# A Macaron block (experts, RWKV attention, experts) on eight cores: loads, order and the split of expert sums rearranged

## Chip, cores and metric

One Trainium2 chip, all 8 of its cores, one launch. Each core works alone on one of the 8 batch entries; nothing is exchanged between cores. The time is device microseconds of the slowest core.

## What is computed

Each core has x of 1024 tokens by 128 features, all in float32. Three blocks follow each other, each with a residual and each behind a layernorm:

```
x = x + 0.5 * ffn(layernorm(x))     # f = 0
x = x + attn(layernorm(x))
x = x + 0.5 * ffn(layernorm(x))     # f = 1
ffn:  scores = x @ gate_w + gate_b ; comb = the 2 best of 8 scores, 0 elsewhere
      out = sum over 8 experts e of comb[:, e] * (relu(x @ w1[e] + b1[e]) @ w2[e] + b2[e])
attn: k, v, r from mixes of x and x shifted by one token (r behind a sigmoid)
      a = e1*a + e2*v ; b = e1*b + e2   (a scan over the tokens, e1 and e2 are exps of k)
      out = ((a / b) * r) @ Wo + bo
```

## The kernel before, in words

The 1024 tokens are cut into 4 units (UNIT = 256 tokens, two tiles of 128). A unit passes through all three blocks, and units follow each other like a pipeline; only the scan ties a unit to the one before. The experts are taken in pairs. Pair j has the number 16·f + 4·u + p (block f, unit u, pair p), so the last unit of the first block has pairs 12 to 15, and the last block's units have 16 to 19, 20 to 23, 24 to 27 and 28 to 31.

ORDER is one text of all steps. Each engine walks through it (`walk`) and issues the steps that are its own, in that order and waiting on semaphores; so an engine is a strict queue, and a step that waits holds up all steps behind it on that engine. The names used below:

- `stat`, `mom`, `rstd`, `neg`, `norm`: layernorm (DVE, DVE, POOL, DVE, and ACT or DVE); the suffix is 0, L (attention) or 1. `yT0`, `yT1`, `y2T` turn the result on PE; `hi` (ACT) and `lo` (DVE) split it into two rounded parts. Unit u is behind the dot: `lo1.2` is the low part of unit 2 in the last block.
- `score` (PE), `sc`, `best`, `comb` (DVE): the gate. `cs` (POOL), `cT` (PE), `cC` (ACT), `bias` (PE), `xb` (DVE): the weighted b2, added to the residual.
- `up.j` (PE, 6 matmuls), `relu.j` (ACT, 2 instructions), `down.j` (PE, 8 matmul records): the experts of pair j. Their results are then weighted and added in one of two ways. `sum.j` does it on DVE, with 4 instructions (2 experts, 2 tiles) of line 788. Pairs whose experts stand in SCALED go the other way: `wa.j` (4 instructions of ACT, line 544) scales, `fold.j` and `join.j` (POOL, lines 481 and 500) add, and `xb` picks the result up on DVE. SCALED holds whole pairs here: 5, 8, 9, 12, 13, 16, 20 and 24.
- `y2`, `diff`, `mix_k/v/r`, `kv`, `dec`, `ev`, `scanB`, `scanA`, `sgE/sgL/sgX`, `r`, `lnB`, `rcp`, `wkv` or `wkvP`, `wkvr`, `o`, `x2`: attention, up to its residual `x2`.

`up` writes into 3 banks in turn, `down` into 2, so `down.j` waits until the sum or the scaling of the pair two before has read its bank. The banks of the gate (SM), of turning (TR) and of attention (AT) are each handed on in ORDER's order. FILL and BUSY put matmuls of ident by ident without a result (`keep_busy`, line 869) ahead of PE's waits: 10 at the start and 9 in FILL. Loads go out at the start, in the order of SYNC_LOADS on SyncE's queue and of ACT_LOADS on ScalarE's, where the activation table is loaded behind the first.

Of the kernel before, what the change touches and what calls it, by code (L numbers as in the profile page):

```python
# [51 lines left out]
y2.0 down.9 relu.12 diff.0 mix_k.0 down.7 wa.9 mix_v.0 mix_r.0 kv.0 sum.7 sgE.0 fold.9 sgL.0 score0.3 dec.0 up.13
x1b.1 statL.1 sc0.3 join.9 up.15 best0.3 comb0.3 relu.13 cT0.2 momL.1 down.12 negL.1 rstdL.1 scanB.0 relu.15 down.10
ev.0 cC0.2 wa.12 scanA.0 cs0.3 bias0.2 up.14 xb0.2 normL.1 fold.12 sum.10 down.11 sgX.0 join.12 lnB.0 r.0 relu.14
sum.11 y2T.1 down.13 rcp.0 y2.1 wkv.0 down.15 diffP.1 wkvr.0 wa.13 mix_v.1 o.0 mix_k.1 fold.13 x2.0 kv.1 stat1.0
join.13 cT0.3 mom1.0 down.14 dec.1 neg1.0 mix_r.1 rstd1.0 statL.2 momL.2 sgE.1 negL.2 ev.1 rstdL.2 cC0.3 scanB.1
norm1.0 bias0.3 xb0.3 sgL.1 yT1.0 scanA.1 hi1.0 x1b.2 normL.2 lo1.0 sum.14 up.16 lnB.1 rcp.1 y2T.2 score1.0 sgX.1
sum.15 wkvP.1 relu.16 up.17 y2.2 up.18 sc1.0 x1b.3 relu.17 statL.3 down.16 diffP.2 momL.3 relu.18 best1.0 comb1.0
rstdL.3 mix_k.2 r.1 wa.16 mix_r.2 down.17 wkvr.1 negL.3 cs1.0 mix_v.2 sgE.2 o.1 normL.3 fold.16 cT1.0 kv.2 x2.1
cC1.0 join.16 stat1.1 sgL.2 bias1.0 up.19 mom1.1 dec.2 xb1.0 rstd1.1 neg1.1 sum.17 y2T.3 down.18 relu.19 ev.2  # L60
scanB.2 y2.3 down.19 norm1.1 scanA.2 sgX.2 diffP.3 sum.18 yT1.1 r.2 hi1.1 lnB.2 lo1.1 rcp.2 mix_r.3 up.22 wkvP.2
# [18 lines left out]
def macaron_kernel(nc, x, packed, w1, w2, b2, att_w, out):  # L80
# [52 lines left out]
    with ExitStack() as ctx:  # L133
# [236 lines left out]

        def rstd_ready(k, u):
# [3 lines left out]
            return rstd_made[k], [n for s, n in order if s == f"rstd{k}" and (k, n) not in RSTD_ON_ACT].index(u) + 1  # L375

        def normed(k, u):
            return (normed_act[k] if (k, u) in NORM_ON_ACT else normed_dve[k]), norm_count(k, u)

        def norm_count(k, u):  # L380
            mine = [n for s, n in order if s == f"norm{k}" and ((k, n) in NORM_ON_ACT) == ((k, u) in NORM_ON_ACT)]
            return mine.index(u) + 1

# [46 lines left out]
        def _(pool):  # L430
# [88 lines left out]

            walk({"rstd0": rsqrt("0"), "rstdL": rsqrt("L"), "rstd1": rsqrt("1"), "shift0": shift_only("0"), "shiftL": shift_only("L"), "shift1": shift_only("1"), "x1b": add_bo, "zero": zero_split,  # L520
                  "cs0": split_weights(0), "cs1": split_weights(1), "fold": fold_pair, "join": join_pair, "diffP": difference, "wkvP": divide})
# [504 lines left out]
```

## Time and profile before

| | |
|---|---|
| time, median of 3 runs | 94.88 us (93.71 to 95.18) |
| time of the profiled execution | 94.83 us |
| its span on the slowest core (core 3) | 93.0 us |
| busy: PE, DVE, ACT, POOL | 82.6, 70.4, 61.9, 37.9 us |
| spans of cores 0 to 7 | 92.2, 90.5, 91.4, 93.0, 90.0, 90.0, 92.7, 92.6 us |
| x of unit 0 first read on DVE, cores 0 to 7 | 4.5, 4.9, 3.8, 5.2, 4.2, 4.4, 5.0, 4.8 us |
| core 3: first sum begins, last sum ends | 19.64 us, 90.98 us |

The span is from the first to the last instruction of a core. The time of the execution has 1.8 us more around it. Busy time of PE is that of its matmuls with their ends modelled, so 89% busy isn't 89% of its peak. Instruction times overlap a little where an engine pipelines them. A timeline merges equal neighbours: "1.14 ... x4" is four instructions in 1.14 us together.

### The profile page before, as it was taken

To read this page: it belongs to the slowest core of one execution; us is meant where nothing else is said; L and a number is where in the kernel's file an instruction comes from. 1 tells how busy PE (TensorE), PEld (TensorE's weight loads), DVE (VectorE), ACT (ScalarE), POOL (GpSimd) and SP (SyncE) were. 2 spreads that over 40 slices of the span, in tenths; PEclk is the share of its full clock that TensorE was granted. 3 is DMA by queue.
4 is the path that set the end of the run, shared out by engine and by line. 5 is a ranking of instruction groups with operands and counts; after the bars stand their busy time and mean duration, and the time that the engine had idled before them with its cause. 6 is when DMAs were issued, how large, how long until landed. Compare 5 with 4: busy or idle time off the path is not lost. (4 is left out here: it accounts for less than half of the span.)

```text
span 93.0 us, 2059 instructions; the slowest of 8 cores (90.0 to 93.0 us)
## 1 busy us (share of the span) xinstructions
PE 82.6 (89%) x598; PEld 76.9 (83%) x598; DVE 70.4 (76%) x286; ACT 61.9 (67%) x174; POOL 37.9 (41%) x90
## 2 busy tenths in 40 slices
...
DMA packets 3323, 2.62 MB, mean 28 GB/s; under 512 B 320, under 2 KB 2800, under 8 KB 3312
## 3 DMA queue, kind: packets, MB, share of 16 engines
...
q10 hardware_dynamic: 896, 0.52, 2.4%
...
q14 instruction: 6, 0.05, 0.2%
HBM read 1.96 MB, written 0.52 MB: 27 GB/s over the span
## 5 line engine op out<-in xcount | busy, mean ns | idle before, releaser
L957 PE MATMUL O<-w_f,H 128*128 128x128 f32 x252 | 33.8, 281 | 1.2 <-DVE OUT L788 0.5
L582 ACT ACTIVATE H<-Z,pack 128x256 f32<-128x256 f32 x64 | 26.1, 481 | 11.3 <-PE Z L934 11.1
L957 PEld LDWEIGHTS O<-w_f,H 128*128 128x128 f32 x252 | 30.8, 194 | 2.8 <-DVE OUT L788 1.3
L930 PE MATMUL Z<-y_hi,w_hi 128*128 128x256 f32 x64 | 20.5, 320 | 0.0
L934 PE MATMUL Z<-y_lo,w_hi 128*128 128x256 f32 x64 | 19.0, 296 | 0.3 <-DVE y_lo L716 0.2
L931 PE MATMUL Z<-y_hi,w_lo 128*128 128x256 f32 x64 | 18.7, 292 | 0.0
L934 PEld LDWEIGHTS Z<-y_lo,w_hi 128*128 128x128 f32 x64 | 12.8, 201 | 0.7 <-DVE y_lo L716 0.7
L930 PEld LDWEIGHTS Z<-y_hi,w_hi 128*128 128x128 f32 x64 | 12.9, 202 | 0.4 <-ACT y_hi L567 0.3
L788 DVE SCALAR_TENSOR_TENSOR OUT<-O,comb,OUT 128x128 f32<-128x128 f32 x42 | 12.6, 343 | 0.7
L931 PEld LDWEIGHTS Z<-y_hi,w_lo 128*128 128x128 f32 x64 | 12.9, 202 | 0.0
L788 DVE SCALAR_TENSOR_TENSOR X<-O,comb,X 128x128 f32<-128x128 f32 x36 | 10.3, 343 | 1.2 <-DVE X L788 0.5
L544 ACT ACTIVATE S<-O,comb 128x128 f32<-128x128 f32 x32 | 9.2, 376 | 2.7 <-issue 1.8
L869 PE MATMUL O<-ident 128*128 128x128 f32 x22 | 5.8, 433 | 3.4 <-DVE st L683 1.7
L473 POOL CAST comb_split<-comb 128x32 fp32r<-128x32 f32 x8 | 1.7, 209 | 16.7 <-DVE comb L751 16.7
L869 PEld LDWEIGHTS O<-ident 128*128 128x128 f32 x22 | 4.9, 314 | 3.9 <-DMA X<-x 2.0
L481 POOL TENSOR_TENSOR fold<-S 128x256 f32<-128x256 f32 x8 | 6.1, 758 | 4.9 <-ACT S L544 4.8
L683 DVE BATCH_NORM_STATS2 st<-X 128x6 f32<-128x128 f32 x16 | 3.8, 280 | 4.5 <-DMA X<-x 4.4
L567 ACT ACTIVATE y_hi<-TR 128x256 fp32r<-128x256 f32 x8 | 3.1, 389 | 5.0 <-PE TR L892 4.9
L454 POOL TENSOR_TENSOR rstd<-var_eps,minus_half 128x2 f32<-128x2 f32 x8 | 5.8, 723 | 0.7
L452 POOL TENSOR_SCALAR var_eps<-mv 128x2 f32<-128x2 f32 x8 | 1.8, 220 | 10.4 <-DVE mv L692 10.4
L716 DVE TENSOR_TENSOR y_lo<-TR,y_hi 128x256 fp32r<-128x256 f32 x8 | 3.3, 414 | 2.7 <-ACT y_hi L567 2.7
L500 POOL TENSOR_TENSOR XA<-X,fold 128x256 f32<-128x256 f32 x6 | 4.4, 730 | 0.5
...
## 6 DMA issues: line engine op xcount, KB each, us to landing
...
X<-x SPq DMA_DIRECT2D x2, 128.0 KB, 6.3
X<-x ACTq DMA_DIRECT2D x2, 128.0 KB, 7.9
...
w_f<-w ACTq DMA_DIRECT2D x1, 128.0 KB, 4.3
w_f<-w SPq DMA_DIRECT2D x1, 128.0 KB, 6.4
pack<-packed ACTq DMA_DIRECT2D x1, 78.5 KB, 6.6
```

The lines of the kernel that those rows point to most:

```text
L454: nc.gpsimd.tensor_tensor(rstd[k][:, here(u)], var_eps[k][:, here(u)], minus_half[:], ALU.pow).then_inc(rstd_made[k], 1)
L481: nc.gpsimd.tensor_tensor(fold[:, n % S_RING], S[:, n % S_RING, 0:UNIT], S[:, n % S_RING, UNIT:2 * UNIT], ALU.add).then_inc(fold_made, 1)
L500: nc.gpsimd.tensor_tensor(flat(XA[f][:, here(u)]), flat(onto[:, here(u)]), part, ALU.add).then_inc(join_made, 1)
L544: last = nc.scalar.activation(S[:, n % S_RING, at:at + P], o_bank(j)[:, at:at + P], ACT.Copy, scale=comb[f][:, u * TILES + c, e:e + 1])
L582: last = nc.scalar.activation(h_slot(j)[:, toks(k)], z_bank(j)[:, toks(k)], ACT.Relu, bias=b1_col[:, e:e + 1])
L683: last = nc.vector.bn_stats(st[k][:, n], LN[k][:, n])
L788: nc.vector.scalar_tensor_tensor(out=dst[:, t], in0=out_bank(j, c)[:, k * UNIT + c * P:k * UNIT + (c + 1) * P], scalar=comb[f][:, t, e:e + ...
L869: nc.tensor.matmul(bank[:, 0:P], ident[:], ident[:], start=True, stop=True)
L930: nc.tensor.matmul(z, w1_hi[:, e], y_hi[f][:, toks(u)], start=True, stop=False)
L931: nc.tensor.matmul(z, w1_lo[:, e], y_hi[f][:, toks(u)], start=False, stop=False)
L934: last = nc.tensor.matmul(z, w1_hi[:, e], y_lo[f][:, toks(u)], start=False, stop=True)
L957: last = nc.tensor.matmul(out_bank(j, c)[:, at:at + P], h_slot(j)[:, at:at + P], w2_f[:, PAIR * p + k], start=True, stop=True)
```

## The change

SYNC_LOADS and ACT_LOADS are rewritten: the first pair of w1 moves from ScalarE's queue to SyncE's, behind x of unit 0; x of unit 2 moves there too; w2 comes as one transfer; the table load is ahead of all ScalarE loads (LOADS_FIRST = 0). Pairs 13 and 24 leave SCALED, so that their `wa`, `fold` and `join` are gone and `sum.13` and `sum.24` are new on DVE. ORDER is rewritten throughout; the numbers of steps of all other kinds stay. FILL has 13 matmuls at six places instead of 9 at five. The diff also adds ways to put norm and xb on POOL, with lists that are empty, so these steps issue nothing.

```diff
-FILL = {'up.2': 2, 'yT1.0': 1, 'up.16': 3, 'down.19': 1, 'up.22': 2}
+FILL = {'up.3': 2, 'o.0': 2, 'r.1': 4, 'yT1.1': 1, 'up.20': 2, 'down.26': 2}
-SYNC_LOADS = ('x.0', 'w1.11', 'w1.23', 'w2.01', 'w2.23', 'x.3', 'att')
-ACT_LOADS = ('w1.00', 'pack', 'x.1', 'x.2', 'b2')
+SYNC_LOADS = ('x.0', 'w1.00', 'w1.11', 'w1.23', 'w2.03', 'x.2', 'x.3', 'att')
+ACT_LOADS = ('pack', 'x.1', 'b2')
+LOADS_FIRST = 0
-SCALED = (((), (2, 3), (0, 1, 2, 3), (0, 1, 2, 3)), ((0, 1), (0, 1), (0, 1), ()))
+SCALED = (((), (2, 3), (0, 1, 2, 3), (0, 1)), ((0, 1), (0, 1), (), ()))
+NORM_ON_POOL = []
+BIAS_ON_POOL = []
 ORDER = """
-zero.0 zero.1 stat0.0 mom0.0 rstd0.0 w1hi.0 norm0.0 vectors.0 yT0.0 gatew.0 w1lo.0 hi0.0 lo0.0 w1hi.1 up.0 w1lo.1
-score0.0 stat0.1 relu.0 up.1 mom0.1 sc0.0 rstd0.1 w1hi.2 best0.0 w1hi.3 w1lo.2 relu.1 comb0.0 up.2 neg0.1 w1lo.3
-cs0.0 norm0.1 stat0.2 down.0 mom0.2 relu.2 stat0.3 rstd0.2 neg0.2 yT0.1 mom0.3 down.1 hi0.1 b2hi.0 rstd0.3 norm0.2
-cT0.0 b2lo.0 up.3 lo0.1 cC0.0 up.7 norm0.3 relu.3 bias0.0 up.5 relu.7 xb0.0 sum.0 up.4 score0.1 relu.4 sum.1 down.2
...
-score1.1 dec.3 mom1.2 down.20 rstd1.2 sc1.1 best1.1 comb1.1 down.21 neg1.2 ev.3 wa.20 cs1.1 scanB.3 up.23 scanA.3
-norm1.2 down.22 fold.20 lnB.3 yT1.2 rcp.3 cT1.1 join.20 r.3 hi1.2 cC1.1 lo1.2 relu.23 wkvP.3 bias1.1 up.24 xb1.1
-wkvr.3 score1.2 sum.21 relu.24 up.25 up.27 sc1.2 relu.25 sum.22 o.3 relu.27 down.23 best1.2 x2.3 comb1.2 down.24
-stat1.3 cs1.2 mom1.3 sum.23 rstd1.3 cT1.2 up.26 wa.24 store.1 down.25 norm1.3 cC1.2 relu.26 fold.24 yT1.3 bias1.2
-hi1.3 down.26 join.24 lo1.3 xb1.2 up.30 sum.25 score1.3 relu.30 up.28 sc1.3 best1.3 up.29 relu.28 comb1.3 sum.26
-cs1.3 down.27 relu.29 cT1.3 down.28 sum.27 cC1.3 bias1.3 xb1.3 store.2 down.29 sum.28 up.31 sum.29 down.30 relu.31
...
+zero.0 zero.1 stat0.0 mom0.0 gatew.0 rstd0.0 norm0.0 vectors.0 w1hi.0 yT0.0 w1lo.0 hi0.0 lo0.0 w1hi.1 up.0 w1lo.1
+score0.0 stat0.1 relu.0 up.1 mom0.1 sc0.0 rstd0.1 w1hi.3 relu.1 w1lo.3 best0.0 neg0.1 up.3 comb0.0 w1hi.2 norm0.1
+cs0.0 w1lo.2 down.0 stat0.2 b2hi.0 stat0.3 relu.3 yT0.1 down.1 mom0.3 b2lo.0 rstd0.3 hi0.1 mom0.2 lo0.1 cT0.0 up.2
+neg0.2 cC0.0 rstd0.2 norm0.3 bias0.0 up.6 relu.2 xb0.0 sum.0 score0.1 norm0.2 up.4 sc0.1 down.2 relu.4 best0.1 sum.1
...
+relu.14 momL.2 comb0.3 up.15 rstdL.2 wkv.0 wa.12 mix_r.1 wkvr.0 mix_v.1 relu.15 cs0.3 o.0 mix_k.1 negL.2 fold.12
+cT0.3 x2.0 sgE.1 kv.1 cC0.3 stat1.0 sgL.1 join.12 bias0.3 mom1.0 sgX.1 down.15 neg1.0 dec.1 rstd1.0 xb0.3 sum.13
+ev.1 norm1.0 scanB.1 r.1 scanA.1 yT1.0 lnB.1 down.14 hi1.0 rcp.1 lo1.0 normL.2 wkvP.1 up.16 sum.14 up.19 relu.16
...
+mix_v.2 cs1.0 wa.16 mix_k.2 up.18 x2.1 kv.2 stat1.1 relu.18 fold.16 mom1.1 neg1.1 rstd1.1 momL.3 dec.2 down.18
+negL.3 mix_r.2 down.17 join.16 norm1.1 ev.2 cT1.0 scanB.2 rstdL.3 cC1.0 sgE.2 yT1.1 scanA.2 bias1.0 hi1.1 sgL.2
+lo1.1 normL.3 xb1.0 up.20 sum.17 sgX.2 score1.1 lnB.2 y2T.3 rcp.2 r.2 sc1.1 relu.20 sum.18 up.21 wkvP.2 y2.3 up.22
+relu.21 wkvr.2 diffP.3 best1.1 down.20 comb1.1 relu.22 mix_k.3 cs1.1 mix_v.3 o.2 wa.20 kv.3 x2.2 mix_r.3 down.19
+stat1.2 fold.20 dec.3 mom1.2 neg1.2 cT1.1 join.20 up.23 sum.19 rstd1.2 cC1.1 sgE.3 bias1.1 ev.3 down.21 sgL.3
+store.0 xb1.1 sgX.3 scanB.3 down.22 norm1.2 sum.21 relu.23 yT1.2 r.3 scanA.3 hi1.2 down.23 lnB.3 lo1.2 rcp.3 sum.22
+score1.2 wkvP.3 up.24 sc1.2 up.25 wkvr.3 relu.24 best1.2 comb1.2 o.3 relu.25 cs1.2 up.26 x2.3 stat1.3 cT1.2 down.24
+cC1.2 mom1.3 relu.26 sum.23 rstd1.3 bias1.2 up.27 xb1.2 store.1 down.25 norm1.3 relu.27 sum.24 yT1.3 hi1.3 down.26
+lo1.3 sum.25 score1.3 up.29 sc1.3 best1.3 up.28 comb1.3 relu.29 sum.26 cs1.3 up.30 relu.28 down.27 relu.30 cT1.3
...
@@ def _(act):
-            load(act, ACT_LOADS[0])
+            for what in ACT_LOADS[:LOADS_FIRST]:
+                load(act, what)
             nc.scalar.preload_act_table_set("natural_log_exp_and_others")
-            for what in ACT_LOADS[1:]:
+            for what in ACT_LOADS[LOADS_FIRST:]:
                 load(act, what)
```

## Rows read from the trace of the kernel before

**Rows 1.** The page: busy us of each engine, share of the span, instructions.

```profile
PE 82.6 (89%) x598; PEld 76.9 (83%) x598; DVE 70.4 (76%) x286; ACT 61.9 (67%) x174; POOL 37.9 (41%) x90
```

**Rows 2.** Cores: span and mean granted clock.

```profile
core 3: 93.0 us, clock 1.000
core 4: 90.0 us, clock 1.000
core 6: 92.7 us, clock 1.000
```

**Rows 3.** Timeline of PE, core 3: start us, us, engine, line, operation.

```profile
12.05 0.41 PE L930 MATMUL Z<-y_hi,w_hi 128*128 128x256 f32 x1
17.67 0.28 PE L930 MATMUL Z<-y_hi,w_hi 128*128 128x256 f32 x1
```

**Rows 4.** Timeline of PE, core 4.

```profile
9.89 0.28 PE L930 MATMUL Z<-y_hi,w_hi 128*128 128x256 f32 x1
```

**Rows 5.** A stretch of core 3: length, busy PE, PEld, DVE, ACT, POOL, then clock, DMA.

```profile
80.00:91.00 11.00, 9.18 (x74) 8.41 (x72) 9.95 (x39) 3.53 (x9) 0.43 (x2) 1.00 0.05 13
```

**Rows 6.** Timeline of DVE, core 3, its idle places; brackets: idle before, releaser.

```profile
17.24 0.42 DVE L672 TENSOR_TENSOR b_split<-b_f,b_split 16x256 fp32r<-16x256 f32 x1 [2.58 <-ACT b_split L532]
21.28 2.36 DVE L788 SCALAR_TENSOR_TENSOR X<-O,comb,X 128x128 f32<-128x128 f32 x8 [0.52 <-DVE X L788]
56.10 0.42 DVE L840 TENSOR_TENSOR X<-TR,X1B 128x256 f32<-128x256 f32 x1 [0.40 <-PE TR L983]
57.80 0.42 DVE L762 TENSOR_TENSOR XB<-SM,XA 128x256 f32<-128x256 f32 x1 [0.36 <-POOL XA L500]
71.14 0.42 DVE L716 TENSOR_TENSOR y_lo<-TR,y_hi 128x256 fp32r<-128x256 f32 x1 [1.36 <-ACT y_hi L567]
71.89 0.42 DVE L762 TENSOR_TENSOR XB<-SM,XA 128x256 f32<-128x256 f32 x1 [0.32 <-PE SM L942]
79.84 0.42 DVE L716 TENSOR_TENSOR y_lo<-TR,y_hi 128x256 fp32r<-128x256 f32 x1 [1.01 <-ACT y_hi L567]
```

**Rows 7.** Timeline of DVE, core 3: work of known steps.

```profile
18.03 0.59 DVE L708 TENSOR_SCALAR Y<-X,mv,rstd 128x128 f32<-128x128 f32 x2
75.06 0.41 DVE L840 TENSOR_TENSOR X<-TR,X1B 128x256 f32<-128x256 f32 x1
77.72 1.11 DVE L708 TENSOR_SCALAR Y<-X,mv,rstd 128x128 f32<-128x128 f32 x2
82.85 2.60 DVE L788 SCALAR_TENSOR_TENSOR OUT<-O,comb,OUT 128x128 f32<-128x128 f32 x8
```

**Rows 8.** Timeline of ACT, core 3, around 70 us.

```profile
68.11 1.14 ACT L544 ACTIVATE S<-O,comb 128x128 f32<-128x128 f32 x4
```

**Rows 9.** Timeline of POOL, core 3.

```profile
78.02 0.73 POOL L481 TENSOR_TENSOR fold<-S 128x256 f32<-128x256 f32 x1 [0.38 <-ACT S L544]
```

**Rows 10.** DMA issues of core 3: size, us from issue to landing.

```profile
w_f<-w ACTq DMA_DIRECT2D x1, 128.0 KB, 4.3
X<-x SPq DMA_DIRECT2D x1, 128.0 KB, 4.5
w_f<-w SPq DMA_DIRECT2D x1, 128.0 KB, 6.4
pack<-packed ACTq DMA_DIRECT2D x1, 78.5 KB, 6.6
```

**Rows 11.** Timeline of core 3, start of ScalarE's queue, and its first wide steps.

```profile
1.20 1.28 ACT L526 ACT_TABLE_LOAD   x1 [1.20 <-PEq L1018]
1.23 0.46 ACTq L401 DMA_DIRECT2D pack<-packed  x1
8.64 0.38 ACT L567 ACTIVATE y_hi<-TR 128x256 fp32r<-128x256 f32 x1 [3.18 <-PE TR L892]
```

**Rows 12.** Timeline of PE, core 3: matmuls without a result.

```profile
48.84 0.83 PE L869 MATMUL Z<-ident 128*128 128x128 f32 x6
```

More of the change, by code:

```diff
@@ L52 @@
[L52 to L61, printed above, removed]
@@ new lines @@
+neg0.2 cC0.0 rstd0.2 norm0.3 bias0.0 up.6 relu.2 xb0.0 sum.0 score0.1 norm0.2 up.4 sc0.1 down.2 relu.4 best0.1 sum.1
+up.5 relu.6 sum.2 down.3 relu.5 yT0.2 comb0.1 up.7 sum.3 hi0.2 cs0.1 down.5 relu.7 lo0.2 x1b.0 statL.0 up.8 momL.0
+score0.2 rstdL.0 relu.8 up.10 sc0.2 wa.5 normL.0 down.8 best0.2 comb0.2 up.9 fold.5 wa.8 yT0.3 cs0.2 cT0.1 down.4
+join.5 cC0.1 hi0.3 relu.10 lo0.3 bias0.1 fold.8 down.6 xb0.1 relu.9 join.8 sum.4 up.11 y2T.0 sum.6 down.9 y2.0
+relu.11 up.12 diff.0 wa.9 mix_v.0 down.7 mix_k.0 relu.12 mix_r.0 cT0.2 kv.0 fold.9 sum.7 cC0.2 sgE.0 join.9 bias0.2
@@ new lines @@
+down.10 dec.0 statL.1 x1b.1 xb0.2 down.11 momL.1 sum.10 rstdL.1 sgL.0 up.13 sgX.0 ev.0 down.12 negL.1 sum.11 relu.13
+score0.3 normL.1 scanB.0 down.13 scanA.0 lnB.0 y2T.1 rcp.0 up.14 x1b.2 sc0.3 y2.1 statL.2 r.0 diffP.1 best0.3
+relu.14 momL.2 comb0.3 up.15 rstdL.2 wkv.0 wa.12 mix_r.1 wkvr.0 mix_v.1 relu.15 cs0.3 o.0 mix_k.1 negL.2 fold.12
+cT0.3 x2.0 sgE.1 kv.1 cC0.3 stat1.0 sgL.1 join.12 bias0.3 mom1.0 sgX.1 down.15 neg1.0 dec.1 rstd1.0 xb0.3 sum.13
+ev.1 norm1.0 scanB.1 r.1 scanA.1 yT1.0 lnB.1 down.14 hi1.0 rcp.1 lo1.0 normL.2 wkvP.1 up.16 sum.14 up.19 relu.16
@@ new lines @@
+sum.15 y2T.2 relu.19 score1.0 up.17 sc1.0 y2.2 x1b.3 wkvr.1 down.16 best1.0 relu.17 diffP.2 statL.3 comb1.0 o.1
+mix_v.2 cs1.0 wa.16 mix_k.2 up.18 x2.1 kv.2 stat1.1 relu.18 fold.16 mom1.1 neg1.1 rstd1.1 momL.3 dec.2 down.18
+negL.3 mix_r.2 down.17 join.16 norm1.1 ev.2 cT1.0 scanB.2 rstdL.3 cC1.0 sgE.2 yT1.1 scanA.2 bias1.0 hi1.1 sgL.2
+lo1.1 normL.3 xb1.0 up.20 sum.17 sgX.2 score1.1 lnB.2 y2T.3 rcp.2 r.2 sc1.1 relu.20 sum.18 up.21 wkvP.2 y2.3 up.22
+relu.21 wkvr.2 diffP.3 best1.1 down.20 comb1.1 relu.22 mix_k.3 cs1.1 mix_v.3 o.2 wa.20 kv.3 x2.2 mix_r.3 down.19
@@ L70 @@
+down.28 sum.27 cC1.3 bias1.3 xb1.3 store.2 down.29 sum.28 up.31 sum.29 down.30 relu.31 sum.30 down.31 sum.31 store.3
 """
@@ L191, in macaron_kernel @@
         XB = [sb(f"XB{f}", [P, TT, P]) for f in range(2)]
+        bias_sb = [sb(f"bias_sb{f}", [P, TT, P]) for f in range(2)]
         H = sb("H", [P, H_RING, PAIR * UNIT])
@@ L269, in macaron_kernel @@
         join_made = sem("join_made")
+        bias_copied = [sem(f"bias_copied{f}") for f in range(2)]
+        xb_pool_made = [sem(f"xb_pool_made{f}") for f in range(2)]
         sum_step = [sem(f"sum_step{f}") for f in range(2)]
@@ L368, in freed @@
             by = EMPTIES[bank_name][before]
+            if by in ("xb0", "xb1"):
+                f = int(by[2])
+                return (bias_copied[f], nth(f"xbC{f}", k)) if (f, k) in BIAS_ON_POOL else with_bias(f, k)
             return EMPTIED_BY[by], nth(by, k)
@@ L375, in rstd_ready, with norm_engine, with_bias @@
             return rstd_made[k], [n for s, n in order if s == f"rstd{k}" and (k, n) not in RSTD_ON_ACT].index(u) + 1
+        def norm_engine(k, u):
+            return "act" if (k, u) in NORM_ON_ACT else "pool" if (k, u) in NORM_ON_POOL else "dve"
         def normed(k, u):
[L378 to L382, printed above, removed]
+            by = norm_engine(k, u)
+            mine = [n for s, n in order if s == f"norm{k}" and norm_engine(k, n) == by]
+            return {"act": normed_act, "pool": normed_pool, "dve": normed_dve}[by][k], mine.index(u) + 1
+        def with_bias(f, u):
+            mine = [n for s, n in order if s == f"xb{f}" and ((f, n) in BIAS_ON_POOL) == ((f, u) in BIAS_ON_POOL)]
+            return (xb_pool_made if (f, u) in BIAS_ON_POOL else xb_made)[f], mine.index(u) + 1
         def walk(steps):
@@ L500, in join_pair, with add_bias, step, norm @@
                 nc.gpsimd.tensor_tensor(flat(XA[f][:, here(u)]), flat(onto[:, here(u)]), part, ALU.add).then_inc(join_made, 1)
+            def add_bias(f):
+                def step(u):
+                    if (f, u) not in BIAS_ON_POOL:
+                        return
+                    onto = (X0, X2)[f]
+                    if joined(f, u):
+                        onto = XA[f]
+                        pool.wait_ge(join_made, nth("join", joined(f, u)[-1]))
+                    elif f == 0:
+                        pool.wait_ge(x_in[u], 16)
+                    else:
+                        pool.wait_ge(x2_made, nth("x2", u))
+                    pool.wait_ge(bias_copied[f], nth(f"xbC{f}", u))
+                    nc.gpsimd.tensor_tensor(flat(XB[f][:, here(u)]), flat(bias_sb[f][:, here(u)]), flat(onto[:, here(u)]), ALU.add).then_inc(xb_pool_made[f], 1)
+                return step
+            def norm(k):
+                def step(u):
+                    if (k, u) in NORM_ON_POOL:
+                        pool.wait_ge(*rstd_ready(k, u))
+                        for n in tiles(u):
+                            last = nc.gpsimd.tensor_scalar(Y[k][:, n], LN[k][:, n], mv[k][:, n, 0:1], rstd[k][:, n:n + 1],
+                                                           ALU.subtract, ALU.mult)
+                        last.then_inc(normed_pool[k], 1)
+                return step
             def add_bo(u):
@@ L518, in divide @@
                 nc.gpsimd.tensor_tensor(wkv[:, toks(u)], A_[:, toks(u)], rcp[:, toks(u)], ALU.mult).then_inc(wkv_made, 1)
[L520 removed]
+            walk({"rstd0": rsqrt("0"), "rstdL": rsqrt("L"), "rstd1": rsqrt("1"), "shift0": shift_only("0"), "shiftL": shift_only("L"), "shift1": shift_only("1"), "x1b": add_bo, "xb0": add_bias(0), "xb1": add_bias(1),
+                  "norm0": norm("0"), "normL": norm("L"), "norm1": norm("1"), "zero": zero_split,
                   "cs0": split_weights(0), "cs1": split_weights(1), "fold": fold_pair, "join": join_pair, "diffP": difference, "wkvP": divide})
```

19 lines of the change are left out of this document (10 added, 9 removed).

## The prediction, made before the changed kernel was run

> **What bounds the kernel now.** I read the page first: PE is busy for 82.6 us and DVE for 70.4 [rows 1]. PE's figure misleads. A pair costs it about 1.6 us (the up and down spacing in its timeline), the 32 pairs some 52 us, and everything else some 18, against 82 us from its first useful matmul to the end; so PE has room for small changes. The timeline of DVE tells more. From its first sum at 19.64 to `x2.3` at 75.06 [rows 7] it stands idle for only about 3.9 us in pieces that a row shows, and from 82.85 to the end at 90.98 it works through sums almost without a pause, the first 8 instructions in 2.60 us [rows 7]. The stretches agree: DVE has 9.95 of 11 us at 80 to 91, ACT 3.53 [rows 5], in which small gaps between dependent sums make up the rest. So DVE sets the end, and the question is how its queue changes: its work, and the places where it waits. Five such places are in [rows 6], and what is behind each is in the other engines' timelines.
>
> The view of the cores gives a second fact. Core 3 spans 93.0 us and core 4 only 90.0 [rows 2], with the same work. In core 3 an `up` matmul still takes 0.41 us at 12 us and 0.28 from 17 on [rows 3]; in core 4 it takes 0.28 at 9.89 [rows 4]. So the array of core 3 runs at 1.2 GHz for some 5 to 6 us longer, though the granted figure says 1.000 in both [rows 2]. With x of unit 0 read at 5.2 us there and at 4.2 in core 4, this makes the 3 us. The metric is the slowest core, and as five of the eight timelines are of the slow kind, that core will nearly always be one of them.
>
> **Two more pairs on DVE: +2.4 us.** `sum.13` and `sum.24` are 4 instructions each. Eight take 2.60 us [rows 7], with start-to-start of a pair between 1.15 and 1.25; I take 2.4. Both fall where DVE is full, so nothing hides them by itself. What leaves ACT (two times 1.14 us [rows 8]) and POOL (two folds and two joins of 0.73 [rows 9]) is worth only what it does to DVE's waits, below.
>
> **Opening, up to the first sum: -0.55 us.** Before, DVE waits 2.58 us for the rounded b2 and issues `lo0.1` behind it [rows 6]; both `up.3` and `up.7` stand ahead of `bias0.0` on PE. After, `b2lo.0` is ahead of `hi0.1`'s result, and one `up` (0.7 us) fewer stands ahead of `bias0.0`. `cC0.0` ends at about 18.1, so the first sum can start at about 19.1 instead of 19.64. Bounds: 0 (`cC0.0` later, as ACT now has `relu.3` and `b2hi.0` ahead of it) to -1.1.
>
> **Loads: 0.** x of unit 0 landed 4.5 us after its issue beside w1's first pair at 4.3; the second transfers of both queues took 6.4 and 6.6 [rows 10]. Pack is issued beside the table load, not behind it [rows 11], so it goes out 0.48 us earlier and as first of its queue; it should land near 5. If it still took 6.6 us it would land at 7.35, and `gatew.0`, now ahead of `norm0.0` on DVE, would hold that (7.25 before) and all that hangs on it back by up to 0.5 us. The first pair of w1 becomes second on SP's queue: 1.21 + 6.4 = 7.6, and 0.42 for `w1hi.0`, which stands ahead of `hi0.0` on ACT; `hi0.0` started at 8.64 [rows 11], so 0.6 us is to spare. The other transfers land by about 12 us in both and their users come later; w2 in one piece of 512 KB delays `down.0` (14.8 us) only if it lands 3 us later than its halves. x.0 itself still has one other transfer beside it, 78.5 KB instead of 128. Its landing bounds the gain: the cores of this same run read it at 3.8 to 5.2 us (the table), so between -1.4 and +0.5, and I take 0, as the row nearest (one transfer at the head of each queue) is the present one.
>
> The Trainium skill (DMA: Bandwidth & Descriptors, "Issuing engines are not separate DMA queues") says that transfers of all issuing engines end on the same 16 engines and interleave there. By that rule nothing is won for x.0 by moving w1 to the other queue while pack takes its place, and the sum is the same 0; by the idea of an x that travels alone it would be up to -1.4.
>
> **The wait at `lo1.2`: -1.5 us.** Before, DVE idles 1.36 us for `y_hi` and 0.32 for the bias [rows 6]. Behind this is ACT's queue: `wa.20` with 1.14 us [rows 8], then `norm1.2`, `lnB.3`, `rcp.3`, `hi1.2`. After, `wa.20` is issued earlier and `lnB.3`, `rcp.3` stand behind `hi1.2`; on DVE `sum.19` and `sum.21` are moved ahead of `lo1.2`. Counted from `comb1.1`: DVE has about 7.1 us of work before `lo1.2`, ACT 6.3 before `hi1.2` ends. The wait should go nearly whole. Bounds 0 to -1.7.
>
> **Three smaller waits: -1.3.** `sum.2` 0.52, `x2.1` 0.40 and `xb1.0` 0.36 [rows 6]. The first gets `sc0.1` and `best0.1` in front, the second two more steps behind `wkvr.1`, and the third goes behind `lo1.1`. Bounds 0 to -1.3.
>
> **The last `lo`: -1.0, and its norm: -0.5.** DVE idled 1.01 us before `lo1.3` [rows 6]; `sum.24` now fills this. `norm1.3` took 1.11 us against 0.59 for the same two instructions elsewhere [rows 7], beside a fold of POOL [rows 9] that is gone. As a check: from `x2.3` to the end were 15.9 us; with `comb1.2` moved ahead (0.4) and `xb1.2` before `norm1.3` it comes to 15.4 after.
>
> **New waits: +1.0.** `xb0.2` now follows `statL.1` directly and needs `cC0.2` behind `wa.9` and two relus of ACT: 0.3. `lo1.0` follows `scanB.1` and `scanA.1` (1.4 us) with `xb0.3` no longer between, while `norm1.0`, `lnB.1` and `hi1.0` need 1.7 on ACT, and on PE four matmuls without a result stand before `r.1`: 6 records are 0.83 us [rows 12], so these are 8 records and 1.0 us. 0.4. `lo1.1` lost the sum ahead of it: 0.3. Bounds 0 to 2.5. The other matmuls without a result stand where PE waits and I cost them at nothing; uncovered, the remaining nine are about 2 us of PE.
>
> **Allowance: +0.3** for waits that appear in a fuller DVE queue at places I can't read from here.
>
> **Sum**: 2.4 - 0.55 - 1.5 - 1.3 - 1.5 + 1.0 + 0.3 = -1.15. The profiled execution took 94.83 us (span 93.0 and 1.8 around it), 0.05 from the median; so 93.7 us.
>
> **Rivals.**
> (a) The waits move instead of going. DVE was idle 3.9 us in 55 us, with three engines that feed each other; if the new order keeps this share, only the opening, the last `lo` and its norm remain as gains: 2.4 - 0.55 - 1.5 = +0.35, 95.2 us. For it: two of the removed waits have a new neighbour of the same kind. Against: the `lo1.2` wait had one clear cause.
> (b) DVE is the limit and the two pairs come on top. Place: DVE from `sum.13` on. If `hi1.2` and `hi1.3` are as late as before in spite of the new order, because the steps ahead of them (`sum.13`, `x2.2`) are later themselves, the 1.5 and the 1.0 stay, and the price is the whole 2.4: 97.2 us, slower. It decides once less than 0.5 us of the waits of [rows 6] is won back net.
> (c) The start gets better than I think: all cores at 2.4 GHz by 10 us, as core 4 is, or x.0 at 3.8 us. That is worth 1.4 to 2.1 us (core 4 and core 6 differ by 2.7 [rows 2], of which x.0 is 0.8), so 91.9. For it: the first matmuls hang on x.0, pack and w1, which all move. Against: all eight cores have to be of the early kind, and BUSY is unchanged.
>
> The Trainium skill (TensorE: Matmul & The Clock Gate, Part 1) says that activity releases a throttle which is on by default and that the moment varies between runs. That would make (c) partly a matter of luck per core, and the slowest of eight cores the unlucky one. The trace agrees: it has an early and a late kind [rows 2 to 4].
>
> **Chances.** The forecast 0.40 (its own range 92.6 to 94.7), (a) 0.24, (b) 0.18, (c) 0.18. A change under about 2% (1.9 us) can't be told from none here, which puts the limits at 93.0 and 96.8. Faster by over 2%: nearly all of (c) and a good third of the forecast, 0.31. Slower: most of (b), 0.16. Within: 0.53. The range 91.9 to 96.4 takes in (a) and (c) and half of the way to (b).
>
> **What would show it.** Right: no idle over 0.5 us before `lo1.2` and `lo1.3`; `norm1.3` back at 0.6; DVE busy for about 72 us; the first sum near 19.1; x.0 landing as before. Wrong: DVE idle in total as large as before with new names (a); `x2.3` past 76 us (b); cores all near 90 or less (c). The step I trust least is the 1.0 for new waits.

## The result

The changed kernel takes 95.07 us (median of 12 runs, 94.70 to 96.20) and the kernel before 94.73 (12 runs, 93.71 to 95.38). The ratio is 1.0076, with a 95% interval of 1.0045 to 1.0107: slower by 0.8%, inside the 2% that one would call no change, but not the 1.2% gain that was forecast. The profiled execution took 94.99 us against 94.83. Ratios here and below are formed without the slow executions (in which one die ran over 1% longer at a lower clock, or which took over 1.5% more than the fastest of the same kernel), so they can differ a little from the quotients of the medians.

The busy row of the changed kernel's page; line numbers are those of the changed file, in which 788 has become 843, 957 is 1012 and 869 is 924:

```profile
PE 81.8 (88%) x606; PEld 76.8 (82%) x606; DVE 71.5 (77%) x294; ACT 60.4 (65%) x166; POOL 35.6 (38%) x86
```

Its cores, by span and granted clock, of which core 6 is the slowest:

```profile
core 2: 90.5 us, clock 0.994
core 6: 93.2 us, clock 0.995
```

DVE has 1.1 us more to do than in [rows 1] and ACT 1.5 less. To see where the time went I cut each core's timeline of DVE at four points: the first read of x of unit 0, the first sum, `x2.3`, and the start of the last two sums. For core 6 of the changed kernel these are:

```profile
4.47 0.49 DVE L736 BATCH_NORM_STATS2 st<-X 128x6 f32<-128x128 f32 x2 [3.61 <-DMA X<-x]
17.64 0.61 DVE L843 SCALAR_TENSOR_TENSOR X<-O,comb,XB 128x128 f32<-128x128 f32 x2 [0.15 <-DVE XB L817]
74.32 0.43 DVE L895 TENSOR_TENSOR X<-TR,X1B 128x256 f32<-128x256 f32 x1 [0.36 <-PE TR L1038]
90.52 0.73 DVE L843 SCALAR_TENSOR_TENSOR OUT<-AT,comb,OUT 128x128 f32<-128x128 f32 x2
```

With the same cuts in all eight cores of both kernels ("early" cores have their array at 2.4 GHz by 10 us, as `up` matmuls of 0.28 instead of 0.41 us show, "late" ones by 13 to 17):

| us | before | after |
|---|---|---|
| x of unit 0 first read, mean of 8 cores | 4.61 | 3.84 |
| opening: from there to the first sum, early cores | 12.3 to 12.5 | 11.3 to 12.3 |
| the same, late cores | 14.3 to 14.5 | 13.2 (core 6) |
| middle: first sum to `x2.3`, all cores | 55.4 | 56.6 to 56.7 |
| tail: `x2.3` to the last two sums, all cores | 15.2 | 16.2 |

From core 3 of before to core 6 of after: x -0.75, opening -1.25, middle +1.26, tail +1.01, in all +0.27 us. The start won 2.0 us and the rest lost a little more. The middle and the tail are the same within 0.05 us in every core of either kernel, so one profile measures them well.

How busy the engines were in the middle and the tail, in core 3 of before and then in core 6 of after (columns as in [rows 5]):

```profile
19.64:75.06 55.42, 52.49 (x404) 48.67 (x403) 48.34 (x187) 46.27 (x135) 27.66 (x54) 1.00 0.02 4
75.06:90.25 15.19, 13.87 (x111) 12.77 (x110) 12.97 (x54) 6.29 (x18) 3.25 (x8) 1.00 0.07 19
```

```profile
17.64:74.32 56.68, 52.88 (x415) 49.65 (x415) 48.92 (x195) 46.46 (x133) 26.79 (x54) 1.00 0.01 4
74.32:90.52 16.20, 13.94 (x114) 12.95 (x112) 13.34 (x53) 6.08 (x17) 1.61 (x5) 1.00 0.06 18
```

DVE is busy for 0.6 and 0.4 us more in them, and idle for 0.7 and 0.6 us more. So of the 2.3 us lost, 1.0 is work and 1.3 is waiting.

DVE's idle places in core 6 of the changed kernel (all those over 0.4 us from the first sum on; brackets as in [rows 6]):

```profile
24.60 0.17 DVE L781 SCALAR_TENSOR_TENSOR sc_part<-SM,half_bias 128x16 f32<-128x16 f32 x1 [0.44 <-PE SM L962]
28.22 0.43 DVE L769 TENSOR_TENSOR y_lo<-TR,y_hi 128x256 fp32r<-128x256 f32 x1 [1.65 <-ACT y_hi L614]
44.96 0.42 DVE L817 TENSOR_TENSOR XB<-SM,XA 128x256 f32<-128x256 f32 x1 [0.85 <-PE SM L997]
49.39 0.42 DVE L769 TENSOR_TENSOR y_lo<-TR,y_hi 128x256 fp32r<-128x256 f32 x1 [1.02 <-ACT y_hi L614]
75.78 0.25 DVE L745 BATCH_NORM_AGGREGATE mv<-st 128x2 f32<-128x6 f32 x2 [0.52 <-DVE st L736]
81.23 0.17 DVE L781 SCALAR_TENSOR_TENSOR sc_part<-SM,half_bias 128x16 f32<-128x16 f32 x1 [0.57 <-PE SM L962]
84.33 1.38 DVE L843 SCALAR_TENSOR_TENSOR OUT<-O,comb,OUT 128x128 f32<-128x128 f32 x4 [0.89 <-PE O L1012]
```

The waits of 0.52, 0.40, 0.36, 1.36, 0.32 and 1.01 us of [rows 6] are all gone, as forecast. New ones stand at `sc0.2`, `lo0.3`, `xb0.3`, `lo1.0`, `mom1.3`, `sc1.3` and `sum.27`. (What `mom1.3` waits for is not known: `stat1.3` on the same engine had ended 0.5 us before.) Three causes can be read from the other engines' timelines. For `xb0.3` and `lo1.0`, POOL and PE:

```profile
42.71 0.20 POOL L477 TENSOR_TENSOR shift_L<-neg_mean_L,rstd_L 128x2 f32<-128x2 f32 x1 [1.11 <-DVE neg_mean_L L752]
42.85 0.21 POOL L492 CAST comb_split<-comb 128x32 fp32r<-128x32 f32 x1
43.51 0.30 PE L971 MATMUL SM<-ident,comb_split 128*128 128x128 f32 x1 [0.98 <-POOL comb_split L494]
47.12 1.16 PE L924 MATMUL AT<-ident 128*128 128x128 f32 x8 [1.38 <-DVE ev L874]
48.12 0.60 PE L1031 MATMUL AT<-mixed_r,att_T 128*128 128x256 f32 x2
48.55 0.38 PE L947 MATMUL TR<-ident,Y 128*128 128x128 f32 x2
```

`cs0.3` (line 492) stands in POOL's queue behind the shift of `rstdL.2`, and this waits for `negL.2`, which the new order has put behind `mix_k.1` on DVE. `cT0.3` is late by it, and `kv.1` and `bias0.3` stand behind `cT0.3` on PE. Then the four matmuls without a result before `r.1` begin only when the bank AT is free (`ev.1`), and hold `r.1` and `yT1.0` back by 1.0 us. In the tail, PE:

```profile
79.24 0.71 PE L924 MATMUL O<-ident 128*128 128x128 f32 x4 [0.50 <-DVE OUT L843]
79.79 1.06 PE L1012 MATMUL O<-w_f,H 128*128 128x128 f32 x8
```

`down.26` needs the bank that pair 24 leaves. Before, ACT read it with `wa.24`; now `sum.24` in DVE's full queue does. The matmuls without a result wait for that bank too and come on top, and `score1.3` is late.

### The profile page after: what moved, and what is told of

The parts are those of the page before. It is cut to its first block, busy times and chain, and to the rows that moved or that the text cites. A ratio compares the mean times of both kernels' runs of the same rounds, so it can differ in the third digit from the quotient of the medians.

```text
span 93.2 us, 2066 instructions; the slowest of 8 cores (90.5 to 93.2 us)
## 1 busy us (share of the span) xinstructions
PE 81.8 (88%) x606; PEld 76.8 (82%) x606; DVE 71.5 (77%) x294; ACT 60.4 (65%) x166; POOL 35.6 (38%) x86
## 4 chain that ended last, share of the span: by engine, by line
DVE 39%; PE 33%; issue 8%; POOL 7%; ACT 5%; DMA 4%; DVEq 0%; POOLq 0%
DVE X L843 13%; DVE OUT L843 10%; PE O L1012 9%; PE Z L985 4%; DMA X<-x 4%; PE Z L989 3%; PE Z L986 3%; PE O L924 3%; POOL rstd_L L473 3%; DVE XB L817 2%; DVE st L736 2%; DVE st_L L736 2%; PE TR L947 1%; PE AT L924 1%; POOL var_eps_L L471 1%
## 5 line engine op out<-in xcount | busy, mean ns | idle before, releaser
L635 ACT ACTIVATE H<-Z,pack 128x256 f32<-128x256 f32 x64 | 26.1, 479 | 14.1 <-PE Z L989 14.1
L985 PE MATMUL Z<-y_hi,w_hi 128*128 128x256 f32 x64 | 21.3, 332 | 0.0
L843 DVE SCALAR_TENSOR_TENSOR OUT<-O,comb,OUT 128x128 f32<-128x128 f32 x46 | 13.7, 344 | 1.4 <-PE O L1012 0.9
L843 DVE SCALAR_TENSOR_TENSOR X<-O,comb,X 128x128 f32<-128x128 f32 x40 | 11.4, 343 | 0.4
L591 ACT ACTIVATE S<-O,comb 128x128 f32<-128x128 f32 x24 | 6.9, 370 | 0.8 <-DVE comb L804 0.5
L500 POOL TENSOR_TENSOR fold<-S 128x256 f32<-128x256 f32 x6 | 4.6, 762 | 5.4 <-ACT S L591 5.4
L563 POOL TENSOR_TENSOR wkv<-A_,rcp 128x256 f32<-128x256 f32 x3 | 2.2, 737 | 8.7 <-ACT rcp L664 5.6
## 6 DMA issues: line engine op xcount, KB each, us to landing
pack<-packed ACTq DMA_DIRECT2D x1, 78.5 KB, 3.5
```

The source lines that it names most:

```text
L500: nc.gpsimd.tensor_tensor(fold[:, n % S_RING], S[:, n % S_RING, 0:UNIT], S[:, n % S_RING, UNIT:2 * UNIT], ALU.add).then_inc(fold_made, 1)
L591: last = nc.scalar.activation(S[:, n % S_RING, at:at + P], o_bank(j)[:, at:at + P], ACT.Copy, scale=comb[f][:, u * TILES + c, e:e + 1])
L635: last = nc.scalar.activation(h_slot(j)[:, toks(k)], z_bank(j)[:, toks(k)], ACT.Relu, bias=b1_col[:, e:e + 1])
L843: nc.vector.scalar_tensor_tensor(out=dst[:, t], in0=out_bank(j, c)[:, k * UNIT + c * P:k * UNIT + (c + 1) * P], scalar=comb[f][:, t, e:e + ...
L985: nc.tensor.matmul(z, w1_hi[:, e], y_hi[f][:, toks(u)], start=True, stop=False)
```

## The experiments

All are edits of the changed kernel, but for 1, 11 and 12, which start from the one before. The ratio is to the kernel before, run on the same chip. Order edits are shown as the step and its new place.

**1. New loads alone.**

```diff
-SYNC_LOADS = ('x.0', 'w1.11', 'w1.23', 'w2.01', 'w2.23', 'x.3', 'att')
-ACT_LOADS = ('w1.00', 'pack', 'x.1', 'x.2', 'b2')
+SYNC_LOADS = ('x.0', 'w1.00', 'w1.11', 'w1.23', 'w2.03', 'x.2', 'x.3', 'att')
+ACT_LOADS = ('pack', 'x.1', 'b2')
...
-            load(act, ACT_LOADS[0])
```

> The kernel before with only the new loads and the table load in front; its order, pairs and FILL are kept. Theory (the loads brought the early x, the new order lost it again): x of unit 0 is first read near 3.8 us instead of 4.7 (mean of cores), the middle (first sum to x2.3) stays 55.4 us and the tail (x2.3 to the start of the last sums) 15.2, and the time falls by 0.9 us to a ratio near 0.99. Rival (an early x is paid for by a late first pair of w1): first sum unchanged, ratio 1.00.

Measured: 93.45 us, ratio 0.9865 (0.9820 to 0.9909). x first read at 3.57 to 4.13 us, mean 3.85; middle 55.4, tail 15.2. One core of it:

```profile
3.84 0.49 DVE L682 BATCH_NORM_STATS2 st<-X 128x6 f32<-128x128 f32 x2 [2.98 <-DMA X<-x]
```

The theory held, and the gain is 1.3%, or 1.2 us. The earlier x explains 0.8 of it; the opening of the late cores, 13.9 to 14.1 us instead of 14.3 to 14.5, can explain the rest.

**2. The changed kernel with the old loads**, the reverse of the diff above.

> The changed kernel with the loads of before, and one load ahead of the table load. Theory: x of unit 0 is read near 4.7 us again, middle 56.7 and tail 16.2 stay, and the time is 0.9 us above the changed kernel, ratio to before near 1.018. Rival (the loads did nothing, the early x is chance): as the changed kernel, 1.008.

Measured: 96.76 us, ratio 1.0184 (1.0119 to 1.0249). x at 3.88 to 5.58 us, mean 4.55; middle 56.6 to 56.7, tail 16.2. So from both sides the loads are worth 1.0 to 1.4%, and the new order with its pairs and FILL, its better opening included, costs 1.8%. The loads also go with fewer late cores: with the old ones (before and this run) 9 of 16 cores have an opening of over 13 us, with the new ones (all the other profiles) 23 of 96. Which of the moved loads does this wasn't tested.

**3. Pair 24 back on ACT.**

```diff
-(((), (2, 3), (0, 1, 2, 3), (0, 1)), ((0, 1), (0, 1), (), ()))
+(((), (2, 3), (0, 1, 2, 3), (0, 1)), ((0, 1), (0, 1), (0, 1), ()))
-sum.24
+wa.24 behind relu.26, fold.24 behind norm1.3, join.24 behind down.26, xb1.2 behind lo1.3
```

> The changed kernel with pair 24 back on ACT and POOL (wa, fold, join), xb1.2 behind lo1.3 again. Theory (the tail is longer because down.26 waits for sum.24 on DVE to empty its bank, and PE is then late for score1.3 and down.27): PE's wait at down.26 and DVE's waits of 0.57 and 0.89 us shrink, tail from 16.2 to about 15.2, ratio near 0.998. Rival (the tail's length is DVE's work, the order of up.29, up.28, up.30 ahead of down.27 is what delays sum.27): the wait of 0.89 stays, tail 15.7 or more.

Measured: 94.72 us, ratio 1.0009 (0.9973 to 1.0044); tail 15.65, middle unchanged. DVE and PE (the last line), in the timeline of core 0:

```profile
76.63 0.43 DVE L769 TENSOR_TENSOR y_lo<-TR,y_hi 128x256 fp32r<-128x256 f32 x1 [1.01 <-ACT y_hi L614]
81.19 1.38 DVE L843 SCALAR_TENSOR_TENSOR OUT<-O,comb,OUT 128x128 f32<-128x128 f32 x4 [0.43 <-PE O L1012]
76.01 0.61 PE L924 MATMUL O<-ident 128*128 128x128 f32 x4
```

PE no longer waits at `down.26`; the wait at `sc1.3` is gone and that at `sum.27` halved, while the old wait at `lo1.3` is back at its 1.01. Moving this pair to DVE cost 0.55 us of the tail's 1.0. The tail came between the two expectations: pair 24 was part of it, and not all. Whether by its bank or by its work on DVE is read from experiment 9.

**4. `negL.2` early**: behind `comb0.3` instead of behind `mix_k.1`.

> The changed kernel with negL.2 moved from behind mix_k.1 to right behind comb0.3 on DVE. Theory (cs0.3 stands behind the shift of rstdL.2 in POOL's queue and that waits for negL.2, so cT0.3, kv.1, dec.1 and ev.1 are all late): POOL's wait of 1.11 us and PE's of 0.98 go, DVE's waits at xb0.3 (0.85) and lo1.0 (1.02) shrink by 0.8 to 1.3 together, middle 55.4 to 55.9, ratio near 0.998. Rival (join.12 or the fills before r.1 are next in line): middle shrinks by less than 0.3.

Measured: 94.67 us, ratio 1.0032 (1.0001 to 1.0062); middle 56.27. POOL doesn't wait for the mean any more and `cs0.3` follows the shift; `xb0.3` on DVE doesn't wait. But `lo1.0` still does:

```profile
43.01 0.42 DVE L817 TENSOR_TENSOR XB<-SM,XA 128x256 f32<-128x256 f32 x1
47.43 0.42 DVE L769 TENSOR_TENSOR y_lo<-TR,y_hi 128x256 fp32r<-128x256 f32 x1 [1.02 <-ACT y_hi L614]
```

So the wait of 0.85 was worth 0.38. As much again went into `neg1.0` on DVE, which took 0.50 us instead of 0.17 because it now ran beside a join on POOL (more on that at the end). The 1.02 has another cause.

**5. FILL empty.**

```diff
-FILL = {'up.3': 2, 'o.0': 2, 'r.1': 4, 'yT1.1': 1, 'up.20': 2, 'down.26': 2}
+FILL = {}
```

> The changed kernel with FILL empty (the 13 matmuls without a result behind the start are gone, BUSY stays). Theory (the four before r.1 lie on PE's path to yT1.0 and lo1.0, the two before down.26 on the path to score1.3 and down.27): DVE's wait of 1.02 at lo1.0 goes, middle about 55.7; DVE's waits in the tail fall by 0.3 to 0.5 together, tail 15.8; nothing drops to 1.2 GHz again. Rival (they stand in PE's waits and cost nothing, or keep the array at 2.4 GHz): middle 56.7, or longer with up matmuls of 0.41 us in it.

Measured: 93.42 us, ratio 0.9926 (0.9885 to 0.9966); middle 55.75 to 55.80, tail 15.73. In core 0 `lo1.0` follows the scan at once:

```profile
44.83 0.73 DVE L883 TENSOR_TENSOR_SCAN A_<-e,A_,ev 128x256 f32<-128x256 f32 x1
45.68 0.42 DVE L769 TENSOR_TENSOR y_lo<-TR,y_hi 128x256 fp32r<-128x256 f32 x1
80.16 1.38 DVE L843 SCALAR_TENSOR_TENSOR OUT<-O,comb,OUT 128x128 f32<-128x128 f32 x4 [0.89 <-PE O L1012]
```

The matmuls without a result cost 0.87 us in the middle and 0.47 in the tail: 1.34 us, more than the 0.27 by which the changed kernel's slowest core is longer.

**6. The turn of unit 3 early**: `yT0.3` behind `up.10` (ahead of `down.8` and `up.9`), `hi0.3` ahead of `wa.5`.

> The changed kernel with yT0.3 moved ahead of down.8 and up.9 on PE, and hi0.3 ahead of wa.5 on ACT. Theory (lo0.3 waits 1.65 us because its turn stands behind down.8 and up.9 on PE and its hi behind wa.5, wa.8 and cC0.1 on ACT): the wait goes, middle 55.0 to 55.4. Rival (DVE then waits for the bias or down.4 right behind): middle shrinks by less than 0.6.

Measured: 95.41, 95.51, 95.70 and 93.45 us, against a median of 94.36 before. The profile is of the 93.45, in which all eight cores were early, so the times say nothing of the edit, and the stretches have to: middle 57.15, 0.5 longer. The theory was wrong, and the rival right only in that DVE waits again right behind:

```profile
23.89 0.41 DVE L769 TENSOR_TENSOR y_lo<-TR,y_hi 128x256 fp32r<-128x256 f32 x1
26.44 0.42 DVE L817 TENSOR_TENSOR XB<-SM,XA 128x256 f32<-128x256 f32 x1 [2.14 <-POOL XA L519]
```

`lo0.3` is done early, and DVE then waits 2.14 us for `join.5`. Behind the 1.65 stood a second chain just as long, over ACT and POOL: in core 6 of the changed kernel `join.5` ended at 28.09 us, and `lo0.3` began at 28.22. The edit then made this chain longer, as ACT now waits for `yT0.3` with `hi0.3`, and `wa.5` behind it starts 0.9 us later, counted from the first sum.

**7. `down.27` early** on PE, right behind `up.29`.

> The changed kernel with down.27 moved on PE from behind up.28 and up.30 to right behind up.29. Theory (the wait of 0.89 before sum.27 is only the order on PE): it goes, tail 15.3. Rival (relu.28 and down.28 get late in its place): tail 16.0 or more.

Measured: 95.34 us, ratio 1.0128 (1.0076 to 1.0180); tail 16.47, 0.28 longer.

```profile
82.20 2.60 DVE L843 SCALAR_TENSOR_TENSOR OUT<-O,comb,OUT 128x128 f32<-128x128 f32 x8
85.80 0.42 DVE L817 TENSOR_TENSOR XB<-SM,X 128x256 f32<-128x256 f32 x1 [0.99 <-PE SM L997]
```

The 8 sums run through, and the wait is back one step further on as 0.99 us for the last bias. The rival was right on the tail, though the wait stands at the bias and not at `down.28`: a change of PE's order only moved its place.

**8. All four edits**, with FILL's first entry left: `negL.2`, the turn, `down.27`, `FILL = {'up.3': 2}`.

> The changed kernel with all of it: negL.2 early, yT0.3 and hi0.3 early, down.27 early, FILL only its first entry. Theory (the losses are separate waits of DVE, and add): middle 56.65 - 0.4 - 1.0 - 1.6 = 53.7, tail 15.0, so 4 us less than the changed kernel and a ratio near 0.97. Rival (DVE's other inputs are nearly as late, so they don't add): middle 54.7, ratio 0.985.

Measured: 93.95 us, ratio 0.9892 (0.9831 to 0.9952); middle 55.97 in seven cores, tail 16.02. The single effects add: 56.65 - 0.38 - 0.87 + 0.50 = 55.90, and 16.19 - 0.47 + 0.28 = 16.00. My sum for it (53.7 and 15.0) was wrong almost only because 6 and 7 have the other sign. In the eighth core the middle is 57.54, of which more below.

**9. The three edits that helped**: `negL.2` early, pair 24 on ACT, `FILL = {'up.3': 2}`.

> The changed kernel with the three edits that helped alone: negL.2 early, FILL only its first entry, pair 24 back on ACT. Theory (these three are what the new order lost beyond the work that it moved to DVE): middle 55.4, tail 15.2 to 15.6, ratio 0.985 to 0.99. Rival (they overlap): middle 55.7 or more, tail 15.7.

Measured: 92.89 us, ratio 0.9849 (0.9801 to 0.9896); middle 55.5 in seven cores, tail 15.65. The middle is that of the kernel before, the tail 0.45 above it. With experiments 3 and 5 this separates two causes in the tail:

| tail, us | matmuls before `down.26` | none |
|---|---|---|
| pair 24 on DVE | 16.19 (changed kernel) | 15.73 (5) |
| pair 24 on ACT | 15.65 (3) | 15.65 (9) |

Neither costs anything worth speaking of by itself. Together they cost 0.5 us: the matmuls without a result wait until DVE has emptied the bank, and the real ones wait for them. What makes the last 0.45 us against the tail of before is open.

**10. Pair 13 back on ACT.**

```diff
-(((), (2, 3), (0, 1, 2, 3), (0, 1)), ((0, 1), (0, 1), (), ()))
+(((), (2, 3), (0, 1, 2, 3), (0, 1, 2, 3)), ((0, 1), (0, 1), (), ()))
-sum.13
+wa.13 behind relu.15, fold.13 and join.13 behind join.12
```

> The changed kernel with pair 13 back on ACT and POOL (wa.13 behind relu.15, fold.13 and join.13 behind join.12). Theory (DVE sets the middle, so sum.13 costs its 1.15 us there): middle 55.5. Rival (DVE waits 0.85 for xb0.3 and 1.02 for lo1.0 around it, so sum.13 stands partly in waits, and join.13 makes xb0.3 later): middle 56.2 to 57.5.

Measured: 94.90 us (94.53 before), ratio 1.0117 (1.0015 to 1.0219), which can't be told from the changed kernel's; middle 56.95, longer by 0.3, and tail 15.83, shorter by 0.36.

```profile
44.66 0.42 DVE L817 TENSOR_TENSOR XB<-SM,XA 128x256 f32<-128x256 f32 x1 [2.26 <-POOL XA L519]
47.98 0.42 DVE L769 TENSOR_TENSOR y_lo<-TR,y_hi 128x256 fp32r<-128x256 f32 x1 [1.26 <-ACT y_hi L614]
```

The wait before `xb0.3` is 2.26 us instead of 0.85, and `lo1.0`'s is longer too, while that at `mom1.3` is gone from the tail. The rival was right, and middle and tail together are the same as with `sum.13`. So in this order it is no net cost: its work stands where DVE would wait for POOL.

**11. New front, old rest**: experiment 1 with the new order as far as `sum.0`, then the order of before, `up.6`/`relu.6` and `up.7`/`relu.7` with changed places.

```diff
-FILL = {'up.2': 2, 'yT1.0': 1, 'up.16': 3, 'down.19': 1, 'up.22': 2}
+FILL = {'up.3': 2, 'yT1.0': 1, 'up.16': 3, 'down.19': 1, 'up.22': 2}
```

> The kernel before with the new loads and the new order up to sum.0, then the order of before (up.6 and up.7 change places), its pairs and its later FILL. Theory (the opening is the good part of the new order: x.0 to first sum 11.3 us in early cores against 11.8 with the old one): opening 11.3 in cores of the early kind, middle 55.4, tail 15.2, ratio near 0.981. Rival (the steps that the opening leaves undone are paid behind the first sum): middle 55.9, ratio as with the new loads alone, 0.987.

Measured: 92.81 us (94.53 before), ratio 0.9819 (0.9779 to 0.9860), the best of all and better than both kernels. Opening 11.25 to 11.65 us in four of the five early cores and 12.1 in the fifth, against a mean of 12.3 in experiment 1; middle 55.45, tail 15.2: nothing of the new front was paid back later. The intervals of 1 and 11 touch, so that the new front gains is shown by this stretch and not by the time.

**12. The same with `FILL = {'up.3': 2}`.**

> As the new front with the old rest, with only the first entry of FILL left. Theory (matmuls without a result in the middle stand on PE's path to yT1.0 and the like): middle shorter by 0.2 to 0.6 us, ratio near 0.978. Rival (in this order they stand in waits): same times; or cores fall back to 1.2 GHz in the middle, which the 0.41 us matmuls would show, and those are 1.5 us longer.

Measured: 95.79 us, ratio 1.0149 (1.0104 to 1.0193): 3.2% above experiment 11 for 7 matmuls less. The theory was wrong, and the second half of the rival is what came. Stretches of core 7 here, and then of core 1 of experiment 11 (length, busy PE, PEld, DVE, ACT, POOL, granted clock, DMA):

```profile
40.00:45.00 5.00, 3.31 (x21) 2.52 (x20) 4.52 (x18) 3.59 (x11) 3.96 (x9) 1.00 0.00 0
45.00:50.00 5.00, 4.33 (x20) 4.06 (x20) 4.46 (x18) 3.29 (x9) 2.42 (x5) 0.61 0.00 2
50.00:56.00 6.00, 5.72 (x35) 5.42 (x33) 3.01 (x13) 4.55 (x13) 2.45 (x7) 0.76 0.00 0
```

```profile
40.00:45.00 5.00, 4.72 (x36) 4.21 (x34) 4.57 (x16) 3.26 (x12) 2.86 (x5) 1.00 0.00 0
45.00:50.00 5.00, 3.68 (x27) 3.32 (x28) 4.74 (x15) 4.84 (x15) 2.75 (x7) 1.00 0.01 2
```

and PE in core 7 of 12, then in core 1 of 11:

```profile
43.93 0.35 PE L940 MATMUL SM<-b_split,combT 128*128 128x256 f32 x1 [1.19 <-ACT combT L571]
44.69 0.41 PE L890 MATMUL TR<-ident,Y 128*128 128x128 f32 x2 [0.41 <-ACT Y L558]
45.66 0.36 PE L928 MATMUL Z<-y_hi,w_hi 128*128 128x256 f32 x1 [0.57 <-ACT y_hi L565]
46.83 0.41 PE L929 MATMUL Z<-y_hi,w_lo 128*128 128x256 f32 x1
```

```profile
46.02 0.35 PE L940 MATMUL SM<-b_split,combT 128*128 128x256 f32 x1 [1.20 <-ACT combT L571]
46.21 0.38 PE L867 MATMUL TR<-ident 128*128 128x128 f32 x2
46.97 0.83 PE L867 MATMUL Z<-ident 128*128 128x128 f32 x6
```

PE waits three times (1.19, 0.41, 0.57) with a single matmul or two between, then the granted clock falls to 0.61 in the mean of the stretch and matmuls take 0.41 us again, 1.2 GHz. It happens once in each of the eight cores, for between 3 and 7 us, and makes the middle 56.6 to 58.1 us. In 11 the same hole has 4 of these matmuls in it (8 records), and the clock stays. The other 3 stand later; that the 4 alone would do wasn't tested.

The Trainium skill (TensorE: Matmul & The Clock Gate, "HAM oscillation — how this bites in real kernels") describes arrays that fall back to half rate in waits and start each new burst cold. The trace agrees in the fall: 0.61 and 0.76 granted behind the hole in 12, 1.00 in 11. The waits here, 1.19 us at most with a matmul or two between, are shorter than those of the page's case. In the changed order with FILL empty (5) no core fell back in the profile, though PE waits 1.38 us there for `ev.1`; one did in 8 (middle 57.54, at about 58 to 61 us) and one in 9 (56.99). Why the clock stays in 5 and falls in 12 is not shown.

## Why the prediction was wrong, step by step

In the terms of the sum, for the two slowest cores: forecast were -0.55 for the opening with the loads, +1.9 for DVE's work (two pairs less `norm1.3`) and -2.5 for its waits. Measured were -2.0, +1.0 and +1.3. The waits were wrong by 3.8 us, and the other two, both better than forecast, hid 2.4 of it. Step by step:

- **Opening, -0.55**: right in kind and about right in size. From the first read of x to the first sum it was -0.5 us in the mean of the early cores (11.9 against 12.4) and -1.2 in the late one; the loads alone have 0.1 and 0.4 of this (experiment 1). Experiment 11 shows it again without the rest of the order.
- **Loads, 0**: wrong. They are worth 0.8 us of x landing earlier and 1.0 to 1.4% of the time (1 and 2). I had written down that x.0's neighbour shrinks from 128 to 78.5 KB and still took the present row as nearest, which put the term at nothing. The Trainium skill (DMA: Bandwidth & Descriptors, "Issuing engines are not separate DMA queues") has the transfers of all queues share the same engines. The trace doesn't speak against it: x.0 landed about 0.2 us behind pack in every core of the changed kernel, and 0.8 us earlier than beside the larger w1. But the 0 that I drew from it is wrong, and the measurement decides. Which part of it helps (the smaller transfer beside x.0, the table load in front, or one transfer less) wasn't separated.
- **Two pairs on DVE, +2.4**: this term can't be added as I did. DVE's busy time rose by 1.1. The sums are there, but the norm of unit 0 for attention (`normL.0`), which had run beside POOL, took 0.60 us instead of 1.55, which I hadn't foreseen, and `neg1.1` 0.75 instead of 0.16. `sum.13` stands in a wait (10), and `sum.24` cost 0.5 only together with two matmuls without a result (3, 5, 9).
- **`lo1.2` -1.5, three small waits -1.3, `lo1.3` -1.0, `norm1.3` -0.5**: each of these waits is gone from the trace, and `norm1.3` takes 0.60 us. The middle nevertheless got 1.25 us longer, since new waits took their places.
- **New waits, +1.0, and the allowance, +0.3**: the failed step. I had `xb0.2`, `lo1.0` and `lo1.1`. Of these only `lo1.0` came, with 1.02 for the 0.4. I missed `lo0.3` (1.65), `sc0.2` (0.44), `xb0.3` (0.85, behind `negL.2` in POOL's queue), `mom1.3` (0.52), `sc1.3` (0.57) and `sum.27` (0.89): 4.9 us. Together that is 5.9 us of new waits over 0.4 us each, for the 1.3 in the sum. I had also priced the other nine matmuls without a result at nothing; all 13 cost 1.34 us (5).
- **Check of the tail, 15.4**: from `x2.3` to the end of the last sum, as there, it was 16.9 us. The check followed DVE's own work alone and not the bank of `down.26`.

Rival (a), the waits move instead of going, came closest, with 95.2 for the 95.07. Its mechanism is what the traces show, but its number is partly luck: it has no gain by the loads and the full 2.4 for the two pairs, and DVE's idle time didn't stay as it was but grew. My argument against it, that one wait had a clear cause, says nothing of the waits that come in its place. Of rival (c), x.0 at 3.8 us came true (3.84 in the mean), and seven of eight cores were early in the profile; the eighth set the time. What all eight would give is seen in experiment 6, where that execution took 93.45 us and the other three 95.4 to 95.7. The prediction also has core 3 at 1.2 GHz for 5 to 6 us longer than core 4; by the `up` matmuls it was at least 6, as the last 0.41 is at 14.6 us in core 3 and the first 0.28 at 8.4 in core 4.

What is left open: the 1.65 us at `lo0.3` have at least two causes of the same length (6), and no run here took both away. The last 0.45 us of the tail are open too.
